# Channel-attention Grams in two row halves, and features divided by the column sums

**Profiler page.** The page is one execution under the profiler, slowest core; times in us unless marked ns, Lnnn a source line. Parts: engine busy times, 40 slices in busy tenths (PEclk is TensorE's granted clock), DMA queues, the critical chain, the costliest instruction groups (busy, mean ns, idle before and its releaser), DMA issues.

```text
span 849.8 us, 18393 instructions
## 1 busy us (share of the span) xinstructions
PE 634.1 (75%) x3918; PEld 533.4 (63%) x3919; DVE 504.0 (59%) x1890; ACT 441.7 (52%) x1585; POOL 413.8 (49%) x563
## 2 busy tenths in 40 slices
PE   2888840069999998077999917989867761799994
PEld 2566640069999998033445416878757751799993
DVE  4478662037777777699214444777766764265562
ACT  2466631049999997044513314656534540466662
POOL 4057777737888888565200101111112775266663
PEclk9956555569999999578999967989875655799998
DMA  6711112123333332543101146333320223333330
GB/s 227 217 37 55 54 54 78 54 61 91 96 90 92 88 89 62 176 131 108 44 1 43 44 137 204 103 126 112 115 99 26 101 97 129 93 108 106 100 100 9
DMA packets 77379, 79.81 MB, mean 94 GB/s; under 512 B 12052, under 2 KB 64280, under 8 KB 77076
## 3 DMA queue, kind: packets, MB, share of 16 engines
q1 hardware_dynamic: 66628, 55.95, 22.0%
q0 software_dynamic: 10704, 23.33, 8.1%
HBM read 46.57 MB, written 33.13 MB: 94 GB/s over the span
## 4 chain that ended last, share of the span: by engine, by line
PE 29%; DVE 9%; DMA 7%; issue 5%; SPq 3%; ACT 3%; POOL 2%; DVEq 0%; POOLq 0%; ACTq 0%
PE ps L1158 5%; PE ps L1023 5%; PE ps L1039 5%; DMA gu_y<-attention_x 4%; PE ps L1110 2%; ACT catB L670 2%; PE ps L1112 1%; DVE stat L1200 1%; SPq L475 1%; PE ps L1144 1%; PE ps L923 1%; PE ps L951 1%; POOL out L591 1%; PE ps L965 1%; DVE X L1494 1%
## 5 line engine op out<-in xcount | busy, mean ns | idle before, releaser
L1023 PE MATMUL ps<-xT,uT 128*128 128x128 f32 x1288 | 175.3, 280 | 0.4
L1023 PEld LDWEIGHTS ps<-xT,uT 128*128 128x128 f32 x1288 | 160.8, 196 | 2.7 <-issue 2.4
L587 POOL DMA_INDIRECT expert_results<-O,dest x105 | 109.2, 1040 | 30.3 <-issue 24.6
L1015 PE MATMUL ps<-ident,XB 128*128 128x128 f32 x161 | 45.3, 281 | 67.8 <-DMA XB<-expert_slots 67.8
L893 ACT ACTIVATE gram_dn<-ps 128x128 f32<-128x128 f32 x256 | 66.5, 309 | 53.8 <-PE ps L1158 53.7
L1433 DVE SCALAR_TENSOR_TENSOR hid<-ps,uT,gate 128x128 f32<-128x128 f32 x210 | 63.9, 346 | 47.2 <-ACT gate L769 46.2
L561 POOL DMA_INDIRECT expert_slots<-travel,pos x63 | 60.6, 963 | 53.4 <-DVE pos L1358 34.8
L1158 PE MATMUL ps<-gu_y,travel 113*128 113x256 f32 x192 | 63.8, 478 | 29.3 <-DMA gu_y<-attention_xf 16.3
L752 ACT ACTIVATE xT<-ps 128x128 f32<-128x128 f32 x161 | 45.5, 283 | 71.9 <-PE ps L1015 61.0
L775 ACT ACTIVATE hid<-ps,uT 128x128 f32<-128x128 f32 x224 | 63.8, 368 | 34.7 <-PE ps L1023 34.7
L650 POOL TENSOR_SCALAR gram_dn<-gram_dn,ginv 128x128 f32<-128x128 f32 x32 | 20.8, 658 | 117.8 <-DVE ginv L1568 117.8
(11 more groups left out here) (253 smaller groups left out, 1335.9 us busy)
## 6 DMA issues: line engine op xcount, KB each, us to landing
XB<-expert_slots SPq DMA_DIRECT2D x56, 130.0 KB
XB<-expert_slots SPq DMA_DIRECT2D x105, 66.0 KB
travel<-expert_results SPq DMA_DIRECT2D x14, 448.0 KB, 4.1
travel<-attention_x SPq DMA_DIRECT2D x48, 98.0 KB
travel<-attention_xf SPq DMA_DIRECT2D x32, 98.0 KB
gu_y<-attention_xf SPq DMA_DIRECT2D x32, 98.0 KB
gu_y<-in_wtab SPq DMA_DIRECT2D x1, 3088.0 KB, 16.5
X<-in_x SPq DMA_DIRECT2D x1, 2688.0 KB, 9.0
```

The costliest lines, as they stand in the source:

```text
L587: po.indirect_dma_start(out=results, out_offset=bass.IndirectOffsetOnAxis(ap=dest[u][:, 0:1], axis=0), in_=O[u % OUT_SLOTS][:, :], in_offs ...
L1015: nc.tensor.transpose(ps[u % 2][:, 0:BLK], XB[u][:, 0:C], ident[:, :]).then_inc(s["T"], 1)
L1023: ins = mm(ps[2 + u % 4][:, c * BLK:(c + 1) * BLK], WB[u % W_SLOTS][:, c * P:(c + 1) * P], xT[u % 2][:, :], start=True, stop=True)
```

**Starting point.**

| what | value |
|---|---|
| median of three runs | 848.88 us |
| the profiled execution's own time | 851.58 us |
| its span in the profile | 849.8 us |
| PE / PEld / DVE / ACT / POOL busy | 75 / 63 / 59 / 52 / 49% of the span |
| attention stage, first Gram to last addition | 510.0 to 630.0 us |

**Task.**

```python
def _attn(feat):                                   # feat: (b, c, 49)
    a = feat / (jnp.linalg.norm(feat, axis=1, keepdims=True) + EPS_ATTN)
    a = jax.nn.relu(jnp.einsum('bcn,bdn->bcd', a, a))          # 128 x 128 for each image
    return a / (jnp.sum(a, axis=1, keepdims=True) + EPS_ATTN)  # divided by column sums

a1 = _attn(xf);  x_5 = jnp.einsum('bcd,bdn->bcn', a1, xf)
a2 = _attn(x_0); x_6 = jnp.einsum('bcd,bdn->bcn', a2, xf)
return _cbr(x_0 + x_5 + x_6, w6)
```

**Change tried.** The separated copy, its zero fills and its loads go. Each image's Gram is a matmul of its own over 49 partitions and 128 columns, alternately from the lower and the upper half of the partitions and into two different banks. The matrices are no longer scaled and added: VectorE writes the chunk's features divided by the column sums (one set per kind, 784 columns, image after image), and TensorE applies both matrices of an image in one accumulation, streaming 98 columns (this image's and the next one's) in each matmul.

```diff
             def load_kind(c, u, k):
...
                     sp.dma_start(att[u][k][rows, :, :], images).then_inc(a_ld[u], 16)
-                    sp.dma_start(apart[u][k][rows, :, h, :], images).then_inc(a_ld[u], 16)
...
-                    sp.wait_ge(a_zero, 2)
+                    sp.wait_ge(c_add, GROUPS)
...
-            po.wait_ge(c_add, GROUPS)
-            po.memset(travel[:, 0:6 * ATT_W], 0.0).then_inc(a_zero, 1)
...
-            over_chunks(po, scale_first)
...
             def grams(c, u, k_th):
-                pe.wait_ge(a_ld[u], 128 * k_th)
-                for b in range(PAIRS):
-                    wait_from(pe, a_relu, 4 * (c - 1) + b + 1)
-                    for k in range(2):
-                        ins = mm(ps[b][:, 2 * k * P:2 * (k + 1) * P], att[u][k][0:64 + NPIX, b, :],
-                                 apart[u][k][0:64 + NPIX, b, :, :], start=True, stop=True)
-                    ins.then_inc(a_gram, 1)
+                pe.wait_ge(a_ld[u], 64 * k_th)
+                for pair in range(2):
+                    wait_from(pe, a_relu, 4 * (c - 1) + 2 * pair + 2)
+                    for k in range(2):
+                        for q in range(2):
+                            at = (2 * k + q) * P
+                            last = k == 1 and q == 1
+                            low = att[u][k][0:NPIX, 2 * pair + q, :]
+                            ins = mm(ps[2 * pair][:, at:at + P], low, low, start=True, stop=True)
+                            if last:
+                                ins.then_inc(a_gram, 1)
+                            high = att[u][k][64:64 + NPIX, 2 * pair + q, :]
+                            ins = mm(ps[2 * pair + 1][:, at:at + P], high, high, start=True, stop=True)
+                            if last:
+                                ins.then_inc(a_gram, 1)
...
             def apply(c, u):
                 wait_from(pe, a_z, c - 1)
-                for b in range(4):
-                    if b % 2 == 0:
-                        pe.wait_ge(a_xs, 2 * c + b // 2 + 1)
+                pe.wait_ge(a_xs, c + 1)
+                for b in (0, 2, 1, 3):
                     for i in range(2):
                         at = image_of(b, i)
-                        image = xf[:, ds(CB * c + at, 1), :].squeeze(1)
-                        ins = mm(ps[4 + u][:, at * NPIX:(at + 1) * NPIX], gram[u][:, 4 * b + i, :], image,
-                                 start=True, stop=True)
+                        for k in range(2):
+                            cols = (CB * k + at) * NPIX
+                            ins = mm(ps[4 + u][:, at * NPIX:(at + 2) * NPIX], gram[u][:, 4 * b + 2 * k + i, :],
+                                     xs_cols[u][:, cols:cols + 2 * NPIX],
+                                     start=k == 0, stop=k == 1, skip_group_check=True)
                 ins.then_inc(a_app, 1)
...
-            def column_scale(c, u):
...
-            def add_matrices(c, u):
...
+            def scale_features(c, u):
+                q = Chain(ve, a_vec, 2 * c)
+                ve.wait_ge(a_relu, 4 * c + 4)
+                q.order(v.tensor_scalar(ginv[u][:, :], gsum[u][:, :], EPS_ATT, None, ALU.add))
+                q.order(v.reciprocal(ginv[u][:, :], ginv[u][:, :]))
+                wait_from(ve, a_app, c - 1)
+                v.tensor_tensor(xs[u], xf[:, :, ds(CB * c, CB)].unsqueeze(1).to_broadcast((P, 2, NPIX, CB)),
+                                ginv[u][:, :].rearrange("p (k b) -> p k b", k=2).unsqueeze(2).to_broadcast((P, 2, NPIX, CB)),
+                                ALU.mult).then_inc(a_xs, 1)
...
             def att_step(c, u):
-                column_scale(c, u)
+                scale_features(c, u)
                 add_products(c - 1, 1 - u)
-                add_matrices(c, u)
```

More of the change, by code:

```diff
@@ L66 @@
 CHUNKS = B // CB
-VEC_FIRSTS = (4, 2)
-KA = 2 + sum(VEC_FIRSTS)
 PAIRS_X = (ROW + 1) // 2
@@ L152, in build @@
         rb_s = [sb(f"rb{r}", [P, E]) for r in range(2)]
-        gu_y12 = sb("gu_y12", [P, max(E * EXPERT_W[0], 2 * SIDE * PW, E * EXPERT_W[1] + 3 * CB * C)])
+        gu_y12 = sb("gu_y12", [P, max(E * EXPERT_W[0], 2 * SIDE * PW)])
         gu_s = [gu_y12[:, 0:E * EXPERT_W[r]] for r in range(2)]
@@ L191, in build @@
                 for k in range(2)] for u in range(2)]
-        apart_cols = [gu_y12[:, E * EXPERT_W[1] + i * 2 * ATT_W:E * EXPERT_W[1] + (i + 1) * 2 * ATT_W] for i in range(3)]
-        apart_cols.append(travel[:, 4 * ATT_W:6 * ATT_W])
-        apart = [[apart_cols[2 * u + k].rearrange("p (m h c) -> p m h c", h=2, c=C) for k in range(2)] for u in range(2)]
+        XS_AT = E * EXPERT_W[1]
+        XS_W = 2 * CB * NPIX
+        xs_cols = [gu_y12[:, XS_AT + u * (XS_W + NPIX):XS_AT + (u + 1) * (XS_W + NPIX)] for u in range(2)]
+        xs = [cols[:, 0:XS_W].rearrange("p (k b n) -> p k n b", k=2, b=CB) for cols in xs_cols]
         A2g = sb("A2g", [P, GW])
@@ L298, in build @@
         a_ld = [sem(f"a_ld{u}") for u in range(2)]
-        a_zero, a_inv, a_first, a_gram, a_relu, a_xs, a_app, a_z, a_vec = (sem(n) for n in ("a_zero", "a_inv", "a_first", "a_gram", "a_relu", "a_xs", "a_app", "a_z", "a_vec"))
+        a_gram, a_relu, a_xs, a_app, a_z, a_vec = (sem(n) for n in ("a_gram", "a_relu", "a_xs", "a_app", "a_z", "a_vec"))
         d_w6 = sem("w6_scaled")
@@ L314, in image_of @@
         def image_of(bank, i):
-            return bank + CB // 2 * i
-        def firsts(h):
-            return [8 * h + m for m in (0, 1, 4, 5)]
+            return 2 * (bank // 2) + i + PAIRS * (bank % 2)
         SPLIT = ((0, HALF), (HALF, ROW))
@@ L892, in relu_step @@
                     for m in range(4):
+                        k, i = divmod(m, 2)
+                        at = CB * k + image_of(b, i)
                         ins = act.activation(gram[u][:, 4 * b + m, :], ps[b][:, m * P:(m + 1) * P], ACT.Relu,
-                                             accum_out=gsum[u][:, 4 * b + m:4 * b + m + 1])
+                                             accum_out=gsum[u][:, at:at + 1])
                     ins.then_inc(a_relu, 1)
@@ L1162, in _ @@
-            xf = catB[:, :].rearrange("p (n b) -> p b n", b=B)
+                        for q in range(2):
[9 more added lines that the diff above has]
+                                ins.then_inc(a_gram, 1)
@@ L1575, in add_matrices @@
-            def add_matrices(c, u):
[L1576 to L1584, removed]
+            xf = catB[:, :].rearrange("p (n b) -> p n b", b=B)
@@ L1586, in add_products @@
             def add_products(c, u):
                 ve.wait_ge(a_app, c + 1)
-                z = uT[:, :].rearrange("p (n b) -> p b n", b=B)[:, ds(CB * c, CB), :]
-                v.tensor_tensor(z, z, ps[4 + u][:, 0:CB * NPIX].rearrange("p (b n) -> p b n", n=NPIX),
+                z = uT[:, :].rearrange("p (n b) -> p n b", b=B)[:, :, ds(CB * c, CB)]
+                v.tensor_tensor(z, z, ps[4 + u][:, 0:CB * NPIX].rearrange("p (b n) -> p n b", n=NPIX),
                                 ALU.add).then_inc(a_z, 1)
-            column_scale(0, 0)
@@ L1593, in _ @@
-            add_matrices(0, 0)
+            for cols in xs_cols:
+                v.memset(cols[:, XS_W:], 0.0)
+            scale_features(0, 0)
             def att_step(c, u):
-                column_scale(c, u)
+                scale_features(c, u)
                 add_products(c - 1, 1 - u)
-                add_matrices(c, u)
             att_step(1, 1)
```

**Outcome.** Run time went down by 2.4%.

The kernel after takes 827.31 us (median of four runs, 826.32 to 828.37), the kernel before 847.96 us beside it: a ratio of 0.976, with a 95% interval of 0.973 to 0.979. That is 20.6 us less.

The account below looks back on a forecast made before the run. The even chunk's buffer bounded the loop, 13.7 us per two chunks; TensorE would take over at 6.0 per chunk. Saving 13.6 us, plus about 1 at first load, minus 2 to 3 at the last products, gave about 12: 837 us, 826 to 860.

Parts of the forecast that it names:

- The chain named first: Loop before: even chunk's buffer, Grams of 5.42 us plus about 8.2 us of load issues and landing, 13.7 us per two chunks.
- the two row halves run side by side as assumed: Grams in the loop: 32 records, lower and upper halves at the same time, 16 x 0.12 = 1.9 us per chunk.
- the sum: Loop: 6.0 us per chunk against 6.85, so 16 x 0.85 = 13.6 us saved; with first load and last products, about 12 us.
- the handovers between Grams and products: TensorE in the loop: added to 5.7 us of Grams and products, they make a chunk 6.0 us.
- What the halved loads do: Even chunk's buffer: 4 issues and half the bytes, an estimated 4.5 us replacing 8.2 us, so it stops setting the pace.
- The tail: End of the stage: the last products, at the lower clock, give back some 2 to 3 us.
- The first load: Start of the stage: about 1 us more saved at the first load.
- the forecast gain of 12 us: Whole kernel: about 12 us saved, giving 837 us.
- priced a product record by its weight load: TensorE's products: the 128-column weight load probably sets 0.119 us per record, so 32 records take 3.8 us, 1.9 more.
- the other side: Loop: halves don't overlap, Grams 3.8 us, chunk 7.7 us, 14 us up, near 863 us; chance of slower 0.25.

**Why the prediction was right, and where its terms were off.**

**The main cause.** Two buffers serve alternate chunks. In the kernel before TensorE waited for the loads into the even chunks' buffer, about 1.4 us for every two chunks, and the Grams behind each wait ran in part at the lower clock: 5.42 us, where the same 16 records take 3.5 to 3.64 us at a clock of 1.00. These two terms make up the 3.1 us between the 13.7 us that two chunks took and the 10.6 us that TensorE's work takes at full clock. With only the second copy's loads taken out of the kernel before (which leaves that data out), the time fell to 824.6 us and the loop to TensorE's work at a clock of 1.00. The change ends the same wait, adds TensorE work (11.55 us for two chunks) and stays at full clock; so it gains 20.6 us, no more than removing those loads does.

**The chain named first was the right one.** The forecast said that the loads and Grams of the even chunk set the pace of the kernel before, that TensorE would take over, and that a chunk would cost 5.7 to 6.0 us. It costs 5.78 us, with Grams of 2.0 and products of 3.8 us, and the two row halves run side by side as assumed. The loop up to the Grams of chunk 14 gained 15.6 us, where the sum had 13.6 us for all 16 chunks; the handovers between Grams and products, sized at 0.3 us per chunk, cost under 0.1.

**What the halved loads do was the weaker step.** The sum replaced 8.2 us of issuing and landing the even chunk's loads by 4.5 us and let that end the wait. With every load issued twice in the kernel after, two chunks still take 11.56 us: a Gram set of 2.0 us returns the buffer so early that the full 8.2 us fit (2.0 + 8.2 = 10.2). Fewer bytes alone ended the wait in the kernel before. With all the bytes, shorter Grams ended it too, and so did longer products (the scaled features alone, 14.04 us for two chunks without a wait). By the medians the run with doubled loads was 2.9 us slower than the kernel after, but their intervals overlap and the profiled spans are equal, so a gain from the halved loads themselves is not shown.

**The tail had the wrong sign.** The forecast gave back 2 to 3 us because the last products would run at the lower clock. In the kernel before they did (0.50, 16 records in 3.63 us). In the kernel after the clock stayed at 1.00 through the wait for the last scaling, 32 records took 3.80 us, and the 14 records of the 1x1 convolution behind them 1.84 us instead of 3.37 us. The stage's end gained 2.3 us, and what follows it 2.5 us. The first load was sized at 1 us and gave 3.6: its landing fell from 4.90 to 2.56 us, its issues took 0.75 us less, and the store ahead of it ended 0.5 us earlier, which no run ties to the change. Against the forecast these terms add up to 11.9 us: 2.0 in the loop, 2.6 at the first load, and 7.3 at the end (4.8 us gained, where 2 to 3 us were to be given back). That is the way from the forecast gain of 12 us to the 23.9 us between the two profiled spans; the medians lie 20.6 us apart, and 827 us is near the lower end of the range of 826 to 860.

**The clock was taken for granted.** The sum priced a product record by its weight load and so gave the 98 columns that each product streams no role. With 49 columns instead, all else kept, the granted clock stayed at 0.50 in nearly the whole loop while TensorE was never idle, and the kernel took 896.9 us: 69.6 us lost. The small Grams and halved loads alone met the same clock and took 846.1 us, no gain; the scaled features alone took 848.4 us, no gain either. These two parts paid only together. That the kernel after would be granted the full clock was in no term of the sum, so to this extent the forecast was lucky; what brings that clock stays open, as wide products added to the small Grams and halved loads alone took 849.1 us, mostly at 0.50. The Trainium skill, page "TensorE: Matmul & The Clock Gate", section "What's actually happening", describes the throttled clock as the resting state, which activity releases. The waits of the kernel before agree with that (a mean clock of 0.88 in its loop). The rows of the two runs in which TensorE was busy for 25 of 25 us at 0.50 do not show it, and there the measurement decides.

**The price of the other side was too high.** The forecast's other case was that the two row halves do not run at the same time; it put the end near 863 us, with Grams of 3.8 us per chunk. With the halves in groups of four matmuls, one group after the other, the kernel took 836.1 us with Grams of 2.75 us. Some overlap was left in that run, so the price without any was not measured.

**What to carry to other kernels.**

When an engine waits for a buffer once per turn, write the buffer's own loop (use, return, issue, landing) beside each engine's work at full clock: the larger sets the pace, and either fewer bytes or an earlier return ends the wait, so removing the suspected loads alone is the cheap first experiment. Read the granted clock beside the busy share in every stretch: a TensorE busy for all of it can still be at half its clock. Before making matmuls smaller or narrower, time each part alone and all parts together, as the small Grams with the halved loads (846.1 us) and the scaled features (848.4 us) were each worth nothing by themselves.

**What the runs showed of the hardware.**

- TensorE without a wait ran for whole stretches at a granted clock of 0.50: 16 Gram matmuls of 49 rows with 8 products of 49 columns per chunk, and the same Grams with 16 products of 49 columns (10.7 us per chunk). With 16 products of 98 columns it was at 1.00 (5.8 us per chunk); with 8 such products it was at 0.50 in the loop but for about 7 us, which ended with a wait of 2.06 us. What in these streams the clock answers to was not isolated.
- Products of 98 and of 49 columns cost nearly the same per record at equal clock: at 1.00, 0.117 us with 98 columns (3.74/32) and 0.109 us with 49 (1.74/16); at 0.50, 0.22 us with 98 (3.58/16, the small Grams and halved loads with wide products) and with 49 (6.99/32).
- VectorE's addition of the products fell from 0.98 us (the last one of the kernel before, with GpSimd idle) to 0.57 us (the last one after) with the order of its walk turned, to eight images inside and pixels outside.
